# Loads of the value tiles issued from GpSimd's queue, and another order of the first steps, in a fused attention and channel-mix layer

### What does this kernel compute?

```python
# x: (4, 2048, 256) float32; E = 256, 16 heads of 16
def attn(x):
    def proj(W, b):
        y = jnp.einsum('nse,fe->nsf', x, W) + b
        return y.reshape(n, s, h, d).transpose(0, 2, 1, 3)      # (n, 16, 2048, 16)
    Q, K, V = proj(Wq, bq), proj(Wk, bk), proj(Wv, bv)
    scores = jnp.einsum('nqhd,nkhd->nhqk', Q, K) * scale
    attn = softmax(scores)
    out = jnp.einsum('nhql,nlhd->nqhd', attn, V)
    return jnp.einsum('nse,fe->nsf', out.reshape(n, s, e), Wo) + bo

def ffn(x):
    x_prev = jnp.concatenate([zeros, x[:, :-1, :]], axis=1)
    xr = mu_r * x + (1.0 - mu_r) * x_prev
    xk = mu_k * x + (1.0 - mu_k) * x_prev
    r = jax.nn.sigmoid(jnp.einsum('btc,dc->btd', xr, W_r))
    k_act = jnp.square(jax.nn.relu(jnp.einsum('btc,dc->btd', xk, W_k)))
    return r * jnp.einsum('btc,dc->btd', k_act, W_v)

x = layernorm(x + attn(x))
x = layernorm(x + ffn(x))
```

### What does the change do?

The eight loads of a slice's values (`load_v`) are issued from GpSimd's queue, at the head of GpSimd's step, in place of SyncE's; their waits are the same. In the first three steps from t = 0 the loads had been issued in two halves around the spreading of the maxima. The four bias loads go to ScalarE's queue, and the loads of bv, of the four later weights and of mu and bo follow the first spreads of queries and keys on SyncE. VectorE does the second `group` copy after take_o and take_attention in the steps 0 to 2, before in step 0 alone.

```diff
--- before.py
+++ after.py
@@ -183,19 +183,6 @@
                 sp.dma_start(xt[a % 2][:, :, :], x_t.rearrange("(c p) n -> p c n", p=P)[:, :, s * SLICE:(s + 1) * SLICE]
                              ).then_inc(x_loaded[a % 2], DMA)
 
-            def load_v(a, sides=range(SIDES)):
-                if a >= 2:
-                    sp.wait_ge(weighed, a - 1)
-                if a < 2:
-                    sp.wait_ge(cleared, a + 1)
-                sp.wait_ge(v_stored, (a + 1) * DMA)
-                for side in sides:
-                    for own in range(TOK_SIDE):
-                        t, first = side * TOK_SIDE + own, own * GROUPS + side * HALF
-                        sp.dma_start(vp[a % 2][t * HEADS:(t + 1) * HEADS, :, :, side * WIDE:side * WIDE + D].rearrange("h u b d -> h (u b) d"),
-                                     v_dram[a][first:first + HALF, :, :].rearrange("u b (h d) -> h (u b) d", d=D)
-                                     ).then_inc(v_loaded[a % 2], DMA)
-
             def load_rows(a):
                 if a >= 2:
                     sp.wait_ge(xb_ready, a - 1)
@@ -232,18 +219,7 @@
             load_w("wqk", wqk_loaded)
             load_x(0)
             load_x(1)
-            for e in range(2):
-                for j in range(2):
-                    sp.dma_start(b_col[e * P // 2:(e + 1) * P // 2, j * ECH:(j + 1) * ECH],
-                                 b_qk.rearrange("(p c) x -> p c x", c=ECH)[:, :, j * 2 + e],
-                                 allow_slow_non_contiguous=True).then_inc(b_loaded, DMA)
             load_w("wv", wv_loaded)
-            sp.dma_start(bv_row[:, :], bv.rearrange("(o f) -> o f", o=1).broadcast_to([P, E])).then_inc(wv_loaded, DMA)
-            for n in ("wo", "wr", "wkk", "wvv"):
-                load_w(n, rest_loaded)
-            for i, a in enumerate((mu_r, mu_k)):
-                sp.dma_start(mu[:, i, :], a).then_inc(rest_loaded, DMA)
-            sp.dma_start(bo_row[:, :], bo.rearrange("(o f) -> o f", o=1).broadcast_to([P, E])).then_inc(rest_loaded, DMA)
 
             for t in range(-2, FULL):
                 p, r = t + 2, t + 1
@@ -257,11 +233,15 @@
                     if t in (-2, 0):
                         spread(p, 1, k_taken)
                     if t == -2:
+                        sp.dma_start(bv_row[:, :], bv.rearrange("(o f) -> o f", o=1).broadcast_to([P, E])).then_inc(wv_loaded, DMA)
                         store_v(p)
+                        for n in ("wo", "wr", "wkk", "wvv"):
+                            load_w(n, rest_loaded)
+                        for i, a in enumerate((mu_r, mu_k)):
+                            sp.dma_start(mu[:, i, :], a).then_inc(rest_loaded, DMA)
+                        sp.dma_start(bo_row[:, :], bo.rearrange("(o f) -> o f", o=1).broadcast_to([P, E])).then_inc(rest_loaded, DMA)
                     if 0 <= r:
-                        load_v(t + 1, (0,))
                         spread_maxima(r)
-                        load_v(t + 1, (1,))
                     if t > -2:
                         store_v(p)
                     if t in (-1, 1, 2):
@@ -271,8 +251,6 @@
                     store_y(t - 4)
                 if p < SLICES:
                     spread(p, 1, k_taken)
-                if 0 <= t + 1 < SLICES:
-                    load_v(t + 1)
                 if 0 <= r < SLICES:
                     spread_maxima(r)
                 if p < SLICES:
@@ -533,6 +511,11 @@
 
             act.wait_ge(halves, 1)
             nc.scalar.activation(first_act[:, :], minus_half[:, :], ACT.Exp).then_inc(tables, 1)
+            for e in range(2):
+                for j in range(2):
+                    act.dma_start(b_col[e * P // 2:(e + 1) * P // 2, j * ECH:(j + 1) * ECH],
+                                 b_qk.rearrange("(p c) x -> p c x", c=ECH)[:, :, j * 2 + e],
+                                 allow_slow_non_contiguous=True).then_inc(b_loaded, DMA)
             act.wait_ge(masked, 2)
             for i in range(2):
                 for ts, rows in zip(raw, odd_rows):
@@ -704,13 +687,13 @@
                     mix_gate(n)
                 if ranks:
                     group(r, 0, qp)
-                    if t != 0:
+                    if not 0 <= t < 3:
                         group(r, 1, kp)
                 if finishes:
                     take_o(o)
                 if attends:
                     take_attention(c)
-                if t == 0:
+                if 0 <= t < 3:
                     group(r, 1, kp)
                 if ranks:
                     maximum(r)
@@ -745,6 +728,19 @@
                 bias = bo_row[:, :].rearrange("p (o f) -> p o f", o=1).broadcast_to([P, 2, E])
                 nc.gpsimd.tensor_tensor(xb[:, :, :], xrow[a % 2][:, :, :], bias, ALU.add).then_inc(xb_ready, 1)
 
+            def load_v(a):
+                if a >= 2:
+                    pool.wait_ge(weighed, a - 1)
+                if a < 2:
+                    pool.wait_ge(cleared, a + 1)
+                pool.wait_ge(v_stored, (a + 1) * DMA)
+                for side in range(SIDES):
+                    for own in range(TOK_SIDE):
+                        t, first = side * TOK_SIDE + own, own * GROUPS + side * HALF
+                        pool.dma_start(vp[a % 2][t * HEADS:(t + 1) * HEADS, :, :, side * WIDE:side * WIDE + D].rearrange("h u b d -> h (u b) d"),
+                                     v_dram[a][first:first + HALF, :, :].rearrange("u b (h d) -> h (u b) d", d=D)
+                                     ).then_inc(v_loaded[a % 2], DMA)
+
             def scales(mv, ve, rs, sh, step, ready, used, c):
                 pool.wait_ge(halves, 1)
                 pool.wait_ge(step, (c + 1) * 4)
@@ -790,6 +786,8 @@
                 p, r, c, o, n = t + 2, t + 1, t, t - 1, t - 3
                 projects, ranks, attends = p < SLICES, 0 <= r < SLICES, 0 <= c < SLICES
                 finishes, feeds = 0 <= o < SLICES, 0 <= n < SLICES
+                if 0 <= t + 1 < SLICES:
+                    load_v(t + 1)
                 if 0 <= o - 1 < SLICES:
                     carry(o - 1)
                 if feeds:
```

### What did one profiled run look like?

The page is one execution under the profiler, slowest core; times in us unless marked ns, Lnnn a source line. Parts: engine busy times, 40 slices in busy tenths (PEclk is TensorE's granted clock), DMA queues, the critical chain, the costliest instruction groups (busy, mean ns, idle before and its releaser), DMA issues.

```text
span 651.2 us, 28210 instructions
## 1 busy us (share of the span) xinstructions
PE 610.3 (94%) x12320; PEld 522.5 (80%) x12320; DVE 394.8 (61%) x816; ACT 262.8 (40%) x482; POOL 212.3 (33%) x395
## 2 busy tenths in 40 slices
PE   5878799999999999999999999999999999998883
PEld 4666678888888888888888888888888888887662
DVE  3353456766656577665666766656667665666672
ACT  1222235344344444433444444334443433444432
POOL 0001223334323423343243343433433343244452
PEclk9998899999999999999999999999999999999998
DMA  8553355445445544554445445444544454443102
GB/s 238 112 123 70 77 115 114 103 94 111 96 79 112 113 108 91 110 108 88 89 113 111 106 92 113 101 87 98 115 109 99 96 105 94 85 98 71 36 18 48
DMA packets 199579, 64.24 MB, mean 99 GB/s; under 512 B 144160, under 2 KB 186656, under 8 KB 199456
## 3 DMA queue, kind: packets, MB, share of 16 engines
q1 hardware_dynamic: 199136, 61.39, 44.3%
q10 hardware_dynamic: 320, 1.05, 0.6%
HBM read 27.27 MB, written 16.78 MB: 68 GB/s over the span
## 4 chain that ended last, share of the span: by engine, by line
PE 86%; SPq 6%; issue 2%; DVE 2%; DMA 1%; ACT 1%; POOL 0%; ACTq 0%; POOLq 0%; DVEq 0%
PE bank_b L291 17%; PE bank_a L299 16%; PE s_ps L346 14%; PE s_ps L371 9%; PE bank_a L291 9%; PE bank_b L299 9%; PE bank_c L291 7%; PE bank_c L313 4%; SPq L215 2%; SPq L195 1%; SPq L230 1%; DMA k_raw<-full 1%; DVE maxima L610 1%; PE bank_d L358 1%; SPq L222 1%
## 5 line engine op out<-in xcount | busy, mean ns | idle before, releaser
L610 DVE TENSOR_REDUCE maxima<-s_ps 128x32 f32<-128x2048 f32 x32 | 73.3, 2292 | 124.6 <-PE s_ps L346 124.6
L752 POOL TENSOR_SCALAR var_eps<-mean_var 128x2 f32<-128x2 f32 x64 | 17.9, 279 | 174.9 <-issue 167.5
L371 PEld LDWEIGHTS s_ps<-vp,probs 128*64 128x64 f32 x2048 | 62.7, 138 | 13.9 <-issue 13.3
L495 ACT ACTIVATE probs<-s_ps 128x2048 f32<-128x2048 f32 x32 | 60.3, 1883 | 26.4 <-PE s_ps L346 26.4
L506 ACT ACTIVATE x<-z,shift,rstd 128x256 f32<-128x256 f32 x56 | 30.5, 592 | 97.0 <-POOL shift L757 97.0
L299 PE MATMUL bank_a<-xt,wqk_by_parity 128*128 128x256 f32 x256 | 62.7, 389 | 7.3 <-DVE wqk_by_parity L686 5.6
L371 PE MATMUL s_ps<-vp,probs 128*64 128x34 f32 x2048 | 66.4, 225 | 2.9 <-issue 1.6
L291 PE MATMUL bank_b<-wvv_sb,k_act 128*128 128x256 f32 x256 | 64.1, 381 | 3.1 <-ACT gate_tanh L525 3.1
L291 PE MATMUL bank_a<-wv_sb,xt 128*128 128x256 f32 x256 | 65.6, 400 | 0.8 <-DMA bv_row<-bv 0.8
L299 PE MATMUL bank_b<-xt,wqk_by_parity 128*128 128x256 f32 x256 | 65.8, 400 | 0.0
L346 PEld LDWEIGHTS s_ps<-kp,qp 32*64 32x64 f32 x4096 | 47.7, 131 | 20.2 <-issue 16.6
(11 more groups left out here) (70 smaller groups left out, 935.6 us busy)
## 6 DMA issues: line engine op xcount, KB each, us to landing
xt<-x_t SPq DMA_DIRECT2D x32, 256.0 KB
q_raw<-full SPq DMA_DIRECT2D x128, 64.0 KB
k_raw<-full SPq DMA_DIRECT2D x128, 64.0 KB, 2.9
v_dram<-v_sb SPq DMA_DIRECT2D x32, 256.0 KB, 2.2
vp<-v_dram SPq DMA_DIRECT2D x256, 32.0 KB, 2.7
xrow<-x_tok SPq DMA_DIRECT2D x32, 256.0 KB
y_out<-y SPq DMA_DIRECT2D x32, 256.0 KB
qp<-max_t SPq DMA_DIRECT2D x64, 8.0 KB
```

Of the source, the lines that this page charges most:

```text
L371: mm = nc.tensor.matmul(s_ps[b * SIDE:(b + 1) * SIDE, first:first + SIDES * WIDE], probs[:, u % TILES, u // TILES * 2 + b, :], vp[a % 2][: ...
L495: nc.scalar.activation(probs[:, :, :, :].rearrange("p i g n -> p (i g n)"), s_ps[:, :], ACT.Exp).then_inc(exp_done, 1)
L610: nc.vector.tensor_reduce(maxima[:, :, :], s_ps[:, :].rearrange("p (i g n) -> p i g n", i=TILES, g=IN_TILE), AX.X, ALU.max).then_inc(max_d ...
L752: nc.gpsimd.tensor_scalar(ve[:, :], mv[:, :, 1], EPS, None, ALU.add).then_inc(ready, 1)
```

### How long did it take before?

| | us |
|---|---|
| median of three timed runs | 652.4 (650.58 to 653.77) |
| the profiled execution: its own time | 653.02 |
| the profiled execution: span of the trace | 651.2 |
| TensorE matmul busy | 610.3 (94%) |
| VectorE busy | 394.8 (61%) |
| ScalarE busy | 262.8 (40%) |
| GpSimd busy | 212.3 (33%) |

### What did the forecast say?

It took SyncE's issues to pace the fill and, with the change, GpSimd's loads ahead of differ to delay every TensorE-bound steady step. 652 - 12 (fill) + 123 (28 steps) = 763, rounded to 765 us, range 650 to 920.

### Did it help?

New time over old: 1.2439, so slower.

The changed kernel takes 811.74 us (median of 4 runs, 809.24 to 815.91) against 651.53 us: a ratio of 1.2439, 95% interval 1.2374 to 1.2505. It is 24% slower. Where a kernel ran more than once, its time and ratio are those of fast runs; with half the loads at the head, two of four executions (735.16 and 736.48 us) lay over 1.5% above the fastest and are left out.

What follows compares the result with a forecast made beforehand.

Steps and rivals of the forecast that it cites:

- the steady step: Steps after the fill: score_rows 4.4 us late in every step, about 123 us over 28 steps.
- the fill: Up to 80 us, paced by issues of SyncE's queue: fewer issues and bias loads there, earlier first spreads, 12 us gained.
- The loop: Steady step, store through GpSimd's loads and VectorE's work to score_rows: scores at 305.1 against 300.65, 4.4 us late.
- store issued to first load on GpSimd: Head of GpSimd's steady step: loads wait for the store to land, 2.2 us by the page's median.
- eight issues: Head of GpSimd's steady step, ahead of differ: eight value loads issued at likeliest 0.75 us each, 6.0 us.
- carry, differ, mix, group, take_o, take_attention, to the scores: Steady step behind the loads: GpSimd's 1.3 us, then VectorE's work in order before score_rows, 8.8 us.
- scores to the next store: End of the steady step: store follows score_rows by a fixed 6.1 us, so lateness returns every step.
- The issue's price: One load's issue from GpSimd: no less than SyncE's 0.67 us, likeliest 0.75; each 0.1 us is 22 us in all.
- The way to the other side: Rival on GpSimd's loads: hand-over under 0.25 us or computing goes on, no steady step grows, 640 us; chance of faster 0.17.
- The slack that this rival counted on: Steady step, from 297.50 + 0.69 to the scores at 300.65: 3 us to spare.

### Why was the prediction right about the steady step and wrong about the fill?

The main cause of the 160 us is that the eight loads stand in GpSimd's order ahead of differ, the token differences on which VectorE's whole step and then TensorE's next scores hang. Four measurements show it. The move to GpSimd alone, without the new first steps, took 801.4 us. The same loads, issued behind differ, took 670.1 us with a steady step of 18.71 us. And with the loads left on SyncE, but 5.5 us of additions that nothing reads on GpSimd at that place, the kernel took 815.9 us (one run). With four loads there in place of eight it took 726.0 us.

**The loop, right.** The prediction added up store landing, eight issues, differ, VectorE's work in its order, scores, values and the next store, and found the sum longer than TensorE's 18.7 us. At full clock the changed kernel's step is 22.83 us, against 23.1 in the prediction (18.7 + 4.4). That the two are so near is in part luck, as parts taken too long and parts taken too short cancel:

| part of the loop | predicted us | measured us |
|---|---|---|
| store issued to first load on GpSimd | 2.2 | 2.72 |
| eight issues | 6.0 | 5.08 |
| carry, differ, mix, group, take_o, take_attention, to the scores | 8.8 | 8.19 |
| scores to the next store | 6.1 | 6.84 |

**The issue's price, near.** It was the least known number, taken from the 0.67 us of SyncE and rounded up to 0.75. GpSimd takes 628 ns (the median of all 256), so 1 us of the eight was too much, and "no less than SyncE" did not hold. The Trainium skill, page "SBUF — State Buffer", section "A bandwidth-pool intuition that's wrong (but worth ruling out)", names ~620 ns for a DMA of GpSimd that runs alone; the trace agrees with 628 ns.

**Scores to the next store, missed.** The prediction held this at a fixed 6.1 us. It is 6.84, since the value projection now waits 0.69 us for ScalarE's k_relu. On ScalarE that stands behind the first layernorm's output, which waits for GpSimd's small layernorm operations. GpSimd is not busy then: it has been idle for 3.95 us, until VectorE's statistics end at 396.36 us. These follow take_o, which follows mix, so this path is late for the same reason as the scores.

**The fill, wrong in sign.** The prediction gave it a gain of 12 us: four issues at a time and the four bias loads taken off SyncE, and the first spreads let ahead of the late weights. The fifth store came 7.4 us later instead. The load of the value bias had been put behind eight spreads, was issued at 16.25 us, and TensorE waited 7.1 us for it before its first value projection; with the bias early and all other new first steps kept, the time is 652.6 us, that of the kernel before. And taking the loads off SyncE brought that store forward by only 1.4 us where the queue move was made alone. The 32 issues taken off were 19 us of the queue's time, and 18 us of it went into waiting: between 20 and 80 us SyncE's queue waited 11.6 us for the row maxima in the kernel before, and 29.6 us with the queue move alone. So the prediction's reading, that the queue's issues pace these steps, was wrong in the main; what makes the maxima come no earlier stays open.

**The clock, left out.** The mean step is 24.10 us, not 22.83: 34 us more over 27 steps, for which the prediction had no term. Of these, 31 us lie between the scores and the next store. At a granted clock of 1.00 (2.4 GHz) seven of these 27 stretches take 6.84 to 7.12 us. In the other twenty the mean granted clock is 0.64 to 0.82, a mixture of its two levels (2.4 and 1.2 GHz), and they take 7.58 to 10.34 us. Three stops of 0.67, 1.19 and 1.91 us within TensorE's matmuls, which end on nothing that the profile shows, make up 3.8 of the 31 us and leave about 27 for the clock. The last 3 us are a longer wait for the store's landing, up to 4.05 us from the store to the first load in place of 2.72. The longest stop and one such wait:

```profile
231.34 0.34 PE L324 MATMUL s_ps<-kp,qp 32*64 32x64 f32 x7 [1.91 <-issue]
431.55 5.09 POOL L740 DMA_DIRECT2D vp<-v_dram  x8 [6.67 <-DMA v_dram<-v_sb]
```

Ahead of these stretches TensorE had waited for mix and for take_attention. With the same loads issued behind differ it does not wait there, and the granted clock is 1.00 in every one of the 27 steps, so the fall of the clock comes with the gaps. The missing term and the sign of the fill are why the predicted 765 us, though in the right direction and within its range, is 47 us short.

The sum as measured, in span: 7.4 (fill) + 27 x 4.08 (loop at full clock, 22.83 against a mean of 18.75) + 34 (27 clock, 4 stops, 3 landing of the store) + 4.4 (behind the last store) = 156.

**The way to the other side, shown wrong.** The prediction's rival, 640 us, needed GpSimd to hand a load over in under 0.25 us, or to go on computing while the descriptors (the lists of what a DMA moves) are made. A load takes 0.63 us, and GpSimd does not go on: carry, its next instruction, starts at 389.28 us, in the moment the eighth load ends. The slack that this rival counted on is 2.46 us, from the end of take_attention at 298.19 us to the scores at 300.65, and not the 3 us that it named. The Trainium skill, page "DMA: Bandwidth & Descriptors", section "SWDGE vs HWDGE vs iDMA", says that descriptors of DMAs issued from GpSimd are computed by GpSimd's own cores; the trace agrees as far as it goes: it books the loads as 162.5 us of GpSimd's busy time.

### What carries over to other kernels?

Here a DMA put on GpSimd's queue was an instruction in that engine's order: its wait and its issue time delayed all that followed. Before moving one, find the first instruction behind the new place that another engine waits for, and close the loop through it; here the slack of 2.5 us at the scores could not bear the 5.1 us of issues on top of the wait for the store, but the same loads a few instructions later left the step at 18.71 us. Gaps in TensorE's work can cost more than their length: of the 5.4 us that the mean step grew, 1 us was a lower clock. And look through a reordered start for the smallest transfer that a first matmul waits for: one bias load, issued too late, held TensorE for 7 us and cost the kernel 6 us.

### What did the runs show of the hardware?

- A load of 32 KB in runs of 64 bytes takes GpSimd 628 ns, less than the 0.67 us a load that SyncE's queue needed in the steady step. From issue to landing it is slower: 4.3 us in the median against 2.7. The GpSimd queue counts 8192 packets for the 256 loads.
- With the same instructions, TensorE's granted clock was 1.00 in all 27 steps from the fifth store to the last when nothing in the steady step kept it waiting (loads on SyncE, or on GpSimd behind differ) and below 1.00 in 23 of 27 when it waited twice a step, 1.3 and 1.9 us (loads ahead of differ).
- A GpSimd load can be held up by VectorE. With the loads later in the step, the first of eight was issued at 417.84 us, while VectorE made its two copies from SBUF to SBUF, and took 2.13 us in place of 0.63, to 0.29 us behind the end of the second copy. This is why the eight took 6.48 us there, and 6.47 to 6.49 us in five other steps between 110 and 575 us.

```profile
417.68 1.05 DVE L587 COPY qp<-q_raw 128x1024 f32<-128x1024 f32 x1
418.64 1.04 DVE L587 COPY kp<-k_raw 128x1024 f32<-128x1024 f32 x1
```

```profile
417.84 2.13 POOL L740 DMA_DIRECT2D vp<-v_dram  x1 [0.29 <-issue]
```

The Trainium skill, page "SBUF — State Buffer", section "SBUF: two separate sides", says that GpSimd cannot write its descriptors while such a float32 copy holds the port pair that the two share. The trace agrees: the load ends only when the copies are through.
